# Attention A: the first group's rows selected on TensorE, the others stacked by DMA into tiles of two heads, maxima copied onto their rows

## The edit

Queries and keys now lie in tiles for two heads: six blocks of 16 rows hold both heads' parts, and the keys exist once for each head, with the other head's rows zero. The first group is stacked by products with selection matrices, which GpSimd builds from the identity, and ScalarE copies them out through a mask. For the other three groups, DMA stacks two heads at a time (18 transfers instead of 24) and GpSimd masks the keys into one tile for each head. The maxima are written by VectorE into columns at the right place, four products by the identity carry them onto their rows, and ScalarE copies them into the queries; no DMA takes part. The order on TensorE, VectorE and ScalarE changes with it: the last rotation follows the first maxima. Six products on constant data ahead of the projection are gone.

```diff
+        qs = sa("qs", [P, PIECES, S], F32R)
+        ks = sa("ks", [P, H, S], F32R)
+        kpair = sa("kpair", [P, 2, 2, S])
+        sel = sa("sel", [P, 2, 2, 2, P], F32R)
+        m2 = sa("m2", [P, TB, P], F32R)
+        parts_0 = sa("parts_0", [P, 2, S], F32R)
...
+        def parts_of(g, a):
+            return parts_1[:, g - 1, a]
+
         def stack_row(eng, g, s, slot, a):
 
-            eng.dma_start((qs, ks)[s][slot * DH:(slot + 1) * DH, g, :, :].rearrange("p h t -> p (h t)").bitcast(F32),
-                          parts[64 * s:64 * (s + 1), g, a]).then_inc(stack_in[g], 16)
+            to = qs[slot * 2 * DH:(slot + 1) * 2 * DH, 2 * g:2 * g + 2, :].bitcast(F32) if s == 0 else kpair[slot * 2 * DH:(slot + 1) * 2 * DH, g % 2]
+            eng.dma_start(to.rearrange("p c t -> p (c t)"), parts_of(g, a)[64 * s:64 * (s + 1)]).then_inc(stack_in[g - 1], 16)
...
+            sp.wait_ge(kpair_zero, 1)
+            sp.wait_ge(qs_zero, 1)
+            for g in range(1, NG):
+                if g == 3:
+                    sp.wait_ge(ks_set, GH)
                 sp.wait_ge(pj_hi, g + 1)
-                for s, slot in ((0, 0), (1, 1), (0, 2), (1, 0)):
+                for s, slot in ((1, 0), (1, 2), (0, 0), (0, 1)):
                     stack_row(sp, g, s, slot, 0)
                 sp.wait_ge(pj_lo, g + 1)
-                for s, slot in ((0, 1), (1, 2)):
+                for s, slot in ((1, 1), (0, 2)):
                     stack_row(sp, g, s, slot, 1)
...
+            pool.memset(kpair[:, :, :, :], 0.0).then_inc(kpair_zero, 1)
+            pool.memset(vg[:, :, :, :], 0.0).then_inc(vg_pad, 1)
+            pool.wait_ge(vg_pad, 1)
+
+            pool.memset(vg[:, :, :, DH:DH + 1], 1.0).then_inc(vg_pad, 1)
...
+            columns = ident.rearrange("p (s r c) -> p s c r", s=2, c=2)
+            pool.wait_ge(ident_in, 16)
+            pool.wait_ge(sel_zero, 1)
+            for s, of_slot in ((0, (0, 0, 1)), (1, (0, 1, 0))):
+                for slot, part in enumerate(of_slot):
+                    pool.tensor_scalar(sel[:, part, s, :, slot * 2 * DH:(slot + 1) * 2 * DH], columns[:, s],
+                                       1.0, None, ALU.mult).then_inc(sel_set, 1)
+            pool.tensor_scalar(ident_r[:, :], ident, 1.0, None, ALU.mult).then_inc(sel_set, 1)
+            pool.tensor_tensor(kones[:, :], ident[:, KROWS:KROWS + PIECE], ident[:, KROWS + PIECE:KROWS + 2 * PIECE],
+                               ALU.add).then_inc(sel_set, 1)
+            pool.wait_ge(pj_lo, 2)
...
+            def stack_keys(g):
+
+                if g == 1:
+                    pool.wait_ge(sel_set, 8)
+                    pool.wait_ge(kmask_set, 1)
+                pool.wait_ge(stack_in[g - 1], STACKED)
+                for c in range(2):
+                    for hh in range(2):
+                        pool.tensor_scalar(ks[:, GH * g + 2 * c + hh, :], kpair[:, g % 2, c], kmask[:, hh:hh + 1], kones[:, hh:hh + 1],
+                                           ALU.mult, ALU.add).then_inc(ks_set, 1)
+
+            stack_keys(1)
...
+            def select_out(c):
+
+                act.wait_ge(sel_mm, 2 * c + 1)
+                act.activation(qs[:, c, :], bank[SEL_BANKS[2 * c]], ACT.Copy).then_inc(sel_out, 1)
+                act.wait_ge(sel_mm, 2 * c + 2)
+                for hh in range(2):
+                    act.activation(ks[:, 2 * c + hh, :], bank[SEL_BANKS[2 * c + 1]], ACT.Identity,
+                                   bias=kones[:, hh:hh + 1], scale=kmask[:, hh:hh + 1]).then_inc(sel_out, 1)
...
+            def max_out(q):
+
+                act.wait_ge(m_tr, q + 1)
+                act.wait_ge(p1_red, 3 * PIECE * (q + 1))
+                act.activation(qs[KROWS:KROWS + 2 * MROWS, q, :], bank[TR_BANK][KROWS:KROWS + 2 * MROWS, :], ACT.Copy).then_inc(m_copied, 1)
+
+            parts_high(0)
+            act.wait_ge(sel_set, 8)
+            act.wait_ge(kmask_set, 1)
+            select_out(0)
+            parts_high(1)
+            select_out(1)
+            parts_high(2)
+            sum_weights(0)
             act.wait_ge(vg_pad, 2)
             values_copied(0)
-            def max_out(q):
-                k, g = divmod(PIECE * q, GH)
-                act.wait_ge(m_tr, q + 1)
-                if q >= 1:
-                    act.wait_ge(m_in[q - 1], 16)
-                act.activation(mT[:, :], bank[TR_BANK][0:MROWS * PIECE * TB, 0:P], ACT.Copy).then_inc(m_copied, 1)
-                act.wait_ge(m_copied, q + 1)
-                act.wait_ge(p1_red, 3 * PIECE * (q + 1))
-                act.dma_start(qs[KROWS:KROWS + MROWS, k, g:g + PIECE, :].rearrange("p h t -> p (h t)").bitcast(F32),
-                              mT[:, :]).then_inc(m_in[q], 16)
+            max_out(0)
+            parts_high(3)
+            values_copied(1)
...
+            rotate_plain(0)
+            rotate_swapped(0)
+            for g in (1, 2):
+                rotate_plain(g)
+                rotate_low(g - 1)
+                rotate_swapped(g)
             dve.wait_ge(mask_in, 16)
             for n in range(STEPS):
                 row_max(n)
+                if n == 0:
+                    rotate_low(2)
                 if n % PIECE == PIECE - 1:
                     split_max(n // PIECE)
+                if n == 1:
+                    rotate_plain(3)
+                    rotate_swapped(3)
+                    rotate_low(3)
...
-                    pe.matmul(bank[TR_BANK], ks[:, 0, 0, 0:P], ks[:, 0, 0, :], start=True, stop=True)
-
-            pe.wait_ge(ks_warm, 1)
+                    pe.matmul(bank[TR_BANK], qs[:, 0, 0:P], qs[:, 0, :], start=True, stop=True)
+
+            pe.wait_ge(warm_one, 1)
             pe.wait_ge(ident_in, 16)
             for h in range(2):
                 ln_transpose_half(0, h)
-                warm_ones(2 + 6 * h)
+                warm_ones(2)
...
+            def select():
+
+                pe.wait_ge(sel_set, 8)
+                for n, to in enumerate(SEL_BANKS):
+                    c, s = divmod(n, 2)
+                    for part in range(2):
+                        if n == 0:
+                            pe.wait_ge((pj_hi, pj_lo)[part], 1)
+                        last = pe.matmul(bank[to], sel[:, part, s, c, :], parts_0[:, part], start=(part == 0), stop=(part == 1))
+                    last.then_inc(sel_mm, 1)
 
             def scores1(n):
 
-                k, g = divmod(n, GH)
-                if g == 0:
-                    pe.wait_ge(stack_in[k], STACKED)
+                if n < GH:
+                    pe.wait_ge(sel_out, 3 * (n // 2) + n % 2 + 2)
+                else:
+                    pe.wait_ge(ks_set, n - GH + 1)
...
-                pe.transpose(bank[TR_BANK][0:MROWS * PIECE * TB, 0:P], m2[:, :].bitcast(F32), ident).then_inc(m_tr, 1)
+                for t in range(TB):
+                    last = pe.matmul(bank[TR_BANK][:, t * P:(t + 1) * P], m2[:, t, :], ident_r[:, :], start=True, stop=True)
+                last.then_inc(m_tr, 1)
...
+            project_parts(0)
+            project_parts(1)
+            select()
+            project_parts(2)
+            scores1(0)
+            scores1(1)
+            project_parts(3)
+            project_tokens(0)
+            scores1(2)
+            transpose_max(0)
+            scores1(3)
+            project_tokens(1)
+            for n in range(4, STEPS + LAG + 2):
```

More of the change, by code:

```diff
@@ L36 @@
 PIECE = 2
-KROWS = 3 * DH
+KROWS = 6 * DH
 PIECES = H // PIECE
@@ L97, in program @@
         mx = sb("mx", [P, PIECE * TB])
-        m2 = sb("m2", [P, MROWS * PIECE * TB], F32R)
-        mT = sb("mT", [MROWS * PIECE * TB, P])
+        ident_r = sb("ident_r", [P, P], F32R)
+        kones = sb("kones", [P, PIECE])
+        kmask = sb("kmask", [P, PIECE])
         rden = sb("rden", [P, TB, GH])
@@ L114, in program @@
         PT = U[:, :].rearrange("p (b g c) -> p b g c", b=2, g=GH)
-        wqk_raw, wv_raw, woa_raw = U[:, 0:1536], U[:, 1536:2048], U[:, 2048:2560]
+        wqk_raw, wv_raw, woa_raw = U[:, 0:1024], U[:, 1536:2048], U[:, 8704:9216]
         trig = U[:, 2560:3584].rearrange("p (i t) -> p i t", i=2)
         rot = U[:, 3584:5632].rearrange("p (u y t) -> p u y t", u=2, y=2)
-        parts = U[:, 5632:9728].rearrange("p (g a t) -> p g a t", g=NG, a=2)
+        parts_1 = U[:, 5632:8704].rearrange("p (g a t) -> p g a t", g=NG - 1, a=2)
         vg = sa("vg", [P, TB, H, 2 * DH])
@@ L176, in program @@
         ffn_in = [sem(f"ffn_in{w}") for w in range(3)]
-        (half_set, warm_set, mask_zero, bf_const, qs_zero, trig_one, ks_warm, wq_zero, wa_hi, wa_lo) = (sem(n) for n in (
-            "half_set", "warm_set", "mask_zero", "bf_const", "qs_zero", "trig_one", "ks_warm", "wq_zero", "wa_hi", "wa_lo"))
+        (half_set, warm_set, mask_zero, bf_const, m2_zero, trig_one, warm_one, qs_zero, kpair_zero, wq_zero, wa_hi, wa_lo) = (sem(n) for n in (
```

(149 more changed lines are left out.)

24 lines of the change are left out of this document (4 added, 20 removed).

## What the kernel has to compute

```python
def _L0_attn_a_ref(x, Wq_sem, Wk_sem, Wq_geo, Wk_geo, Wv, Wo):
    q_sem = _split_heads(x @ Wq_sem.T, H)          # H = 16 heads, 8 + 8 columns each
    k_sem = _split_heads(x @ Wk_sem.T, H)
    q_geo = _rope(_split_heads(x @ Wq_geo.T, H))
    k_geo = _rope(_split_heads(x @ Wk_geo.T, H))
    v = _split_heads(x @ Wv.T, H)
    q = jnp.concatenate([q_sem, q_geo], axis=-1)
    k = jnp.concatenate([k_sem, k_geo], axis=-1)
    scores = jnp.einsum('bhqd,bhkd->bhqk', q, k) * scale
    scores = jnp.where(causal, scores, jnp.finfo(jnp.float32).min)
    attn = jax.nn.softmax(scores, axis=-1)
    out = jnp.einsum('bhqk,bhkd->bhqd', attn, v)
    ...
    return out @ Wo.T
...
x = x + attn_a(layernorm(x)); x = x + ffn(layernorm(x))
x = x + attn_b(layernorm(x)); x = x + ffn(layernorm(x))
```

## Where the time went without the edit

| | |
|---|---|
| time, median of 2 runs | 297.28 us (296.26 to 298.29) |
| the profiled execution's own time | 296.85 us |
| its span (slowest core) | 294.8 us |
| TensorE busy | 255.4 us (87%) |
| VectorE busy | 210.0 us (71%) |
| ScalarE busy | 155.9 us (53%) |
| GpSimd busy | 130.0 us (44%) |
| chain of waits: DMA of the maxima | 5% of the span |

### One profiled run, no edit

The page is one execution under the profiler, slowest core; times in us unless marked ns, Lnnn a source line. Parts: engine busy times, 40 slices in busy tenths (PEclk is TensorE's granted clock), DMA queues, the critical chain, the costliest instruction groups (busy, mean ns, idle before and its releaser), DMA issues.

```text
span 294.8 us, 4772 instructions; the slowest of 8 cores (291.9 to 294.8 us)
## 1 busy us (share of the span) xinstructions
PE 255.4 (87%) x1623; PEld 215.3 (73%) x1623; DVE 210.0 (71%) x504; ACT 155.9 (53%) x318; POOL 130.0 (44%) x129
## 2 busy tenths in 40 slices
PE   8896918999977896898999896999959989898895
PEld 6684716676556685687898795898958979897784
DVE  7588823797666899746968959589596795947544
ACT  8834004577642344036958276365763666746242
POOL 9740000000402048755778296584874848271400
PEclk9998575999999999799999799799997999999999
DMA  6969994000011044300003103022030000000001
GB/s 159 284 154 122 123 125 100 6 2 1 4 50 77 0 160 161 128 0 0 3 0 122 40 0 127 1 71 91 0 126 2 0 3 0 2 0 0 0 2 37
DMA packets 7767, 16.83 MB, mean 57 GB/s; under 512 B 1280, under 2 KB 3840, under 8 KB 7744
## 3 DMA queue, kind: packets, MB, share of 16 engines
q1 hardware_dynamic: 7600, 16.47, 23.1%
q10 hardware_dynamic: 144, 0.07, 0.1%
HBM read 13.06 MB, written 0.26 MB: 45 GB/s over the span
## 4 chain that ended last, share of the span: by engine, by line
PE 44%; DVE 24%; POOL 11%; issue 10%; DMA 5%; ACT 5%; DVEq 0%; POOLq 0%; ACTq 0%
PE psum L1461 8%; PE psum L1106 6%; DMA qs<-mT 5%; PE psum L1310 5%; PE psum L1487 3%; PE psum L1225 3%; PE psum L1186 3%; DVE attn L930 3%; PE psum L1206 3%; DVE kst L937 3%; POOL ninv L443 2%; PE psum L1323 2%; POOL kvinv L439 2%; DVE qinv L952 2%; DVE res L1024 1%
## 5 line engine op out<-in xcount | busy, mean ns | idle before, releaser
L801 DVE CUSTOM_DVE_ANT_0 xn<-psum,maskrow 128x512 f32<-128x512 f32 (+1 forms) x64 | 27.4, 487 | 15.3 <-PE psum L1186 15.0
L632 ACT ACTIVATE relu<-psum,bias,scale 128x256 f32<-128x256 f32 x64 | 31.8, 568 | 6.5 <-PE psum L1448 4.9
L400 POOL TENSOR_TENSOR w_lo<-w_raw,w_hi 128x512 fp32r<-128x512 f32 (+1 forms) x24 | 29.3, 1232 | 11.9 <-DVE w_hi L870 11.9
L1461 PE MATMUL psum<-attn,vsb 128*128 128x256 f32 x128 | 33.9, 413 | 0.0
L559 ACT ACTIVATE U<-psum 128x512 f32<-128x512 f32 (+1 forms) x48 | 22.1, 531 | 19.3 <-PE psum L1211 19.3
L930 DVE TENSOR_TENSOR attn<-relu 128x512 f32<-128x512 f32 x32 | 27.6, 869 | 4.2 <-ACT relu L632 4.1
L1461 PEld LDWEIGHTS psum<-attn,vsb 128*128 128x128 f32 x128 | 26.0, 213 | 3.4
L380 POOL TENSOR_SCALAR thr<-total 128x3 f32<-128x3 f32 x1 | 0.2, 196 | 59.6 <-ACT total L580 59.6
L435 POOL TENSOR_TENSOR kvinv<-kvss,expo 128x8 f32<-128x8 f32 x8 | 13.1, 1636 | 29.4 <-DVE kvss L977 29.4
L1206 PE MATMUL psum<-qs,ks 128*128 128x512 f32 (+1 forms) x64 | 18.3, 386 | 7.8 <-DMA qs<-mT 7.8
L1186 PE MATMUL psum<-ks,qs 128*128 128x512 f32 (+1 forms) x64 | 19.1, 427 | 3.1 <-DMA ks<-U 2.4
(11 more groups left out here) (207 smaller groups left out, 771.6 us busy)
## 6 DMA issues: line engine op xcount, KB each, us to landing
w_raw<-in_wb SPq DMA_DIRECT2D x8, 896.0 KB, 4.7
ffn_raw<-in_w SPq DMA_DIRECT2D x3, 768.0 KB, 9.1
qs<-U SPq DMA_DIRECT2D x12, 128.0 KB, 7.6
ks<-U SPq DMA_DIRECT2D x12, 128.0 KB, 8.2
qw_raw<-in_wq SPq DMA_DIRECT2D x4, 256.0 KB, 4.4
U<-in_wqk SPq DMA_DIRECT2D x2, 384.0 KB, 7.1
xres<-in_x SPq DMA_DIRECT2D x2, 256.0 KB, 3.8
U<-in_consts SPq DMA_DIRECT2D x2, 128.0 KB, 7.0
```

What stands on the lines that cost most here:

```text
L400: pool.tensor_tensor(w_lo[p % 2][:, at], w_raw[p % 2][:, at], w_hi[p % 2][:, at].bitcast(F32), ALU.subtract).then_inc(w_lo_set, 1)
L632: act.activation(relu[hh][:, j, :], bank[SIM_BANKS[j // 2]][:, (j % 2) * OWN:(j % 2 + 1) * OWN], ACT.Relu, bias=bias[p % 2][:, j, hh:hh + ...
L801: last = dve.tensor_tensor_reduce(masked[:, (3 * n + j) % 2, c:c + w], bank[to][:, c:c + w], maskrow[:, S - w:S], 1.0, -3.0e38, ALU.add, A ...
L1461: last = pe.matmul(bank[AGG_BANKS[hh]][:, 0:OWN], vsb[p % 2][:, j, hh, :], attn[hh][:, j, :], start=(j == 0), stop=(j == TB - 1))
```

## A guess before measuring

Where the change acts, the prediction took the kernel as bound by data its own DMA moves. Sum: 297.3 - 11 (earlier start) - 3 (two later waits) + 3 (added products) = about 286 us, range 281 to 293.

## Measured

The edit saved 1.4% of the run time.

The changed kernel takes 293.48 us (median of 11 runs), the kernel before 297.78 us (median of 10): a ratio of 0.9859, 95% interval 0.984 to 0.9878. It is faster, by 1.4%.

What follows compares the result with a forecast made beforehand.

Steps and rivals of the forecast that it cites:

- The start near 34 us, 11 us earlier: Second pass of scores (the exponentials' scores): would start near 34 us instead of 45.24, saving 11 us.
- 12.02 us of the chain as something to be won: Wait from issue of the first pair's maxima (33.18 us) to landing (45.24), one 12.02 us piece; removing every maxima transfer removes it.
- 3 us from the two later waits: Waits for later pairs' maxima, two chain pieces of 1.9 us: removing the transfers gives back about 3 us.
- 3 us for the added products: Stretch that TensorE fills: four products instead of one for each pair's maxima, put at 3 us for eight pairs.
- GpSimd keeps pace with its masks: Masking twelve heads of keys on GpSimd: a 128x512 pass at 1.29 us stays under the roughly 2 us per head.
- The case that the prediction held to be the strongest against it: GpSimd mask passes take over 3 us, scores wait for keys through the whole loop, added work comes on top: about 299 us.
- Little lost behind the attention: Stages after the attention: little of the gain is lost there, as they wait for its result; no size given.

## Afterwards

### Why the prediction was wrong

The main cause of the measured 4.3 us, and of its being so small, is when the second pass of scores can start: 45.24 us before, 41.82 us after, and whatever is gained there reaches the end nearly in full. Five kernels show it (starts and stretches are medians over the eight cores of one execution, us):

| kernel | time | second pass starts | from there to the first output addition | from that to the end of the core's span |
|---|---|---|---|---|
| before | 297.78 | 44.8 | 46.1 | 203.1 |
| changed | 293.48 | 41.4 | 45.3 | 204.5 |
| before, with the copied maxima alone | 292.25 | 39.0 | 45.6 | 204.3 |
| changed, with the maxima by DMA | 294.02 | 41.5 | 45.2 | 203.8 |
| changed, with the last group's low part two heads later | 289.95 | 36.2 | 45.5 | 204.3 |

The DMA that carried the maxima is gone. But the new order put the last group's rotation and a round trip through ScalarE ahead of the third head's maxima. Moving only the low part of that group behind the fourth head brought the start on the slowest core from 41.82 to 37.75 us and the time to 289.95 us. Copying the maxima alone, in the old kernel and its old order, brought the start to 39.62 us and the time to 292.25 us, better than the whole change. Single starts below are those of the slowest core.

Point by point:

- **The start near 34 us, 11 us earlier. This step failed.** The prediction summed VectorE's work (four rotations and four heads of maxima from 14 us on) and took it as gap-free. In the trace of the changed kernel VectorE ends the fourth head's maxima at 39.7 us. It waits 2.0 us for the third projection, ahead of which TensorE does the selection's products, 1.2 us for the last projection, which runs partly at half clock, and 1.5 us for the ScalarE copy: 4.7 us. Four of its passes are also stretched, by 2.2 us in all (below). And the sum stopped too early. Between the fourth head's scores and the second pass stand the second half of the values and the fifth head's scores, which bring TensorE from 38.8 to 41.8 us. Of these waits only the one for the ScalarE copy was taken out by a run (the low part moved later). The others are read from the trace, and the 37.75 us reached is still 3.8 us later than the 34 us predicted.
- **12.02 us of the chain as something to be won.** The piece was real (23 of the 24 stacking transfers had been issued when it began, the last came 0.07 us later), but TensorE waited only for 7.2 us of it; the rest covered its own work. Its waits in the kernel before (in all, times, longest):

```profile
PE psum L1206 <- DMA qs<-mT: 7.8, 3, 7.2
```

The run with the copy alone gained 5.6 us at the start, of which 5.3 us show in the time. In the changed order the copy brings nothing that can be told: with the transfers put back the kernel took 294.02 us, its interval overlaps the changed kernel's, and its second pass started at 41.77 us.
- **3 us from the two later waits, 3 us for the added products: zero together.** The sum comes out, in part by luck. By the row above TensorE stood idle for only 0.6 us of the later waits, so that term was too large. Four products take 0.45 us in the chain, and the single transposition 0.12 us in the run that kept it in the new order, so eight pairs cost an estimated 8 x 0.33 = 2.6 us. In the new order the transfers cost 1.9 us of waits against that, and the attention is equally long with either (45.3 and 45.2 us). What did shorten it against the kernel before is the clock, which no term of the sum held. In the kernel before the four cores whose granted clock was still 0.50 from 48 to 50 us took 46.4 to 46.7 us for the attention; the four on which it had begun to rise (0.56 to 1.00) took 45.4 to 45.9, nearly as in the changed kernel (45.1 to 45.6).
- **GpSimd keeps pace with its masks.** Right: 0.82 us for each, less than the 1.29 us taken from the rows before, and TensorE never waits for one. The case that the prediction held to be the strongest against it, passes of over 3 us, did not come.
- **Little lost behind the attention.** Nearly right: by the table 0.8 to 1.4 us are lost there. From core to core the loss goes with the granted clock. Two cores of the changed kernel were granted 0.97 from 120 us on and took 202.2 and 202.1 us from the first output addition to the end, no longer than any core before (202.3 to 203.6); the three that were granted 0.94 took 204.7 to 205.0. One with 0.96 took 204.7 as well, so the clock need not be all of it, and what lowers it there was not tested.

### What to carry to other kernels

A piece of the chain of waits is what an event lasts, not what its removal brings: count the time in which the engine behind it has nothing else to do, and then look for the instructions that its program order places before the point. When a wait is removed by a new order, put each slow round trip through another engine where its result is needed, not where its input is ready. Try the smallest part of a large change by itself; here one replaced transfer, without the new layout or the selection, was worth more than the whole as it was ordered (292.25 against 293.48 us), and less than the whole with one step moved (289.95 us).

### What the runs showed of the hardware

VectorE passes over 128x512 with both inputs in SBUF can get longer beside GpSimd passes of the same size; in these rows those with one input in PSUM do not. VectorE's and GpSimd's timelines of the changed kernel:

```profile
18.95 0.69 DVE L852 TENSOR_TENSOR U<-U 128x512 f32<-128x512 f32 x1
...
31.34 0.69 DVE L850 TENSOR_TENSOR U<-psum,U 128x512 f32<-128x512 f32 x1 [1.19 <-PE psum L1225]
...
31.76 1.30 POOL L420 TENSOR_TENSOR woa_lo<-U,woa_hi 128x512 fp32r<-128x512 f32 x1
...
32.07 1.54 DVE L852 TENSOR_TENSOR U<-U 128x512 f32<-128x512 f32 x1
...
33.28 3.65 POOL L415 TENSOR_SCALAR ks<-kpair,kmask,kones 128x512 fp32r<-128x512 f32 x4 [0.22 <-DMA qs<-U]
...
35.07 1.22 DVE L838 TENSOR_TENSOR U<-U 128x512 fp32r<-128x512 f32 x1 [1.46 <-ACT U L562]
...
36.21 0.68 DVE L873 CUSTOM_DVE_ANT_0 xn<-psum,maskrow 128x512 f32<-128x512 f32 x1
```

The addition of L852 takes 0.69 us at 18.95 us, where GpSimd does nothing, and 1.54 us at 32.07; the low part takes 1.22 us instead of 0.68, while a row maximum from PSUM, with GpSimd still in its masks, keeps its 0.68 us. The Trainium skill, "SBUF — State Buffer", section "SBUF: two separate sides", calls the port pair that the two engines share an exclusive lock, which a VectorE operation with two SBUF inputs takes against a GpSimd operation that reads SBUF. The trace agrees for the passes shown. The overlap alone does not decide it: at 16.23 us, beside two short GpSimd passes (128x128 and 128x2), the same addition took 0.69 us. And in the kernel before, where VectorE's pass of this kind (16.05 us) started 0.1 us ahead of GpSimd's, VectorE kept its 0.70 us and GpSimd's pass took 1.74 us instead of 1.29.

A pause of TensorE can cost twice. In the changed kernel the granted clock is 0.50 from 38 to 40 us, behind the 3.28 us in which TensorE waited for the third head's maxima. With the last group's low part moved later that wait is 0.78 us, and the clock stays at 1.00. In the kernel before it stands at 0.50 up to 50 us, behind the 7.2 us in which TensorE waited for the first maxima. The lower clock made twelve products last 2.43 us instead of 1.43.

The same pause does not cost the same on every core. With the low part moved later, all eight cores wait 2.0 us for the first head's maxima. Behind it the clock falls to 0.50 on four of them and stays at 1.00 on the other four. First the waits of the slowest core (core 7), then the stretch behind the first wait on core 7 and on core 1:

```profile
25.65 1.71 PE L1286 MATMUL psum<-ks,qs 128*128 128x512 f32 x4 [1.99 <-DVE mx L873]
...
34.34 1.34 PE L1286 MATMUL psum<-ks,qs 128*128 128x512 f32 x4 [0.78 <-DVE mx L873]
```

```profile
26.00:28.00 2.00, 1.90 (x6) 1.58 (x6) 2.00 (x10) 1.02 (x2) 0.00 (x0) 0.50 1.07 161
...
26.00:28.00 2.00, 1.87 (x9) 1.37 (x9) 2.00 (x8) 1.18 (x2) 0.00 (x0) 1.00 1.06 160
```

The four that keep the clock start the second pass at 35.6 to 35.7 us, the others at 36.7 to 37.7. In the changed kernel the clock falls behind the same wait on seven of the eight cores.

The transfer of 8 KB that took 12.02 us was issued on ScalarE's queue, among 128 KB transfers issued on SyncE's, the last two of which took 12.2 and 12.3 us. The Trainium skill, "DMA: Bandwidth & Descriptors", section "Issuing engines are not separate DMA queues", says that transfers started by different engines run on the same 16 DMA engines. The trace agrees: the small transfer landed about as late as the large ones issued beside it.
